# Experts' second bias: four batches in one product with a block table of b2

**Profile.** The page is one execution under the profiler, slowest core; times in us unless marked ns, Lnnn a source line. Parts: engine busy times, 40 slices in busy tenths (PEclk is TensorE's granted clock), DMA queues, the critical chain, the costliest instruction groups (busy, mean ns, idle before and its releaser), DMA issues.

```text
span 384.4 us, 9375 instructions
## 1 busy us (share of the span) xinstructions
PE 326.1 (85%) x3298; PEld 246.0 (64%) x3298; DVE 263.8 (69%) x725; ACT 215.7 (56%) x438; POOL 129.5 (34%) x211
## 2 busy tenths in 40 slices
PE   2575699999989999999999999968988887746755
PEld 0353588887868677767677767757777676423543
DVE  7576667999837854853534444695799999567993
ACT  2235347778775754344333335534767677846883
POOL 7435452234551211011010110125767575421341
PEclk9979559999999999999999999986999999966895
DMA  7748984545158823810370200023455440000111
GB/s 199 165 128 204 214 219 119 179 131 162 35 166 159 131 71 68 169 39 2 79 195 19 41 3 0 11 52 113 130 146 160 132 130 4 3 0 8 29 34 41
DMA packets 60284, 37.39 MB, mean 97 GB/s; under 512 B 46780, under 2 KB 54740, under 8 KB 60244
## 3 DMA queue, kind: packets, MB, share of 16 engines
q1 hardware_dynamic: 51732, 34.15, 35.1%
q10 hardware_dynamic: 8512, 2.71, 3.0%
HBM read 24.60 MB, written 9.44 MB: 89 GB/s over the span
## 4 chain that ended last, share of the span: by engine, by line
PE 61%; DVE 25%; ACT 5%; issue 4%; DMA 3%; ACTq 1%; DVEq 0%
PE ps_ym L1643 15%; PE ps_h L1633 14%; DVE negs L1178 9%; PE ps_s L1016 6%; PE ps_vn L1052 6%; PE ps_e L1034 5%; DMA x_all<-in_x 3%; PE ps_oy L1087 2%; PE ps_oy L1077 2%; DVE gu L1899 2%; DVE negs L1186 2%; PE ps_tf L2038 1%; DVE negs L1189 1%; PE ps_b L1660 1%; PE ps_vn L1062 1%
## 5 line engine op out<-in xcount | busy, mean ns | idle before, releaser
L1178 DVE TENSOR_REDUCE negs<-ps_s 128x8 f32<-128x1024 f32 x64 | 77.7, 1218 | 12.0 <-PE ps_s L1016 11.5
L1263 ACT ACTIVATE probs<-ps_e 128x512 f32<-128x512 f32 x128 | 69.7, 595 | 12.3 <-PE ps_e L1034 10.9
L1552 DVE SCALAR_TENSOR_TENSOR x_all<-ps_ym,c_g,x_all 128x128 f32<-128x128 f32 (+1 forms) x128 | 35.9, 344 | 54.9 <-PE ps_ym L1643 51.4
L1643 PEld LDWEIGHTS ps_ym<-w,hid 128*128 128x128 f32 x512 | 60.7, 192 | 8.2 <-issue 6.5
L1759 ACT ACTIVATE hid<-ps_h,b 128x512 f32<-128x512 f32 x64 | 43.0, 684 | 36.3 <-PE ps_h L1633 35.2
L1643 PE MATMUL ps_ym<-w,hid 128*128 128x128 f32 x512 | 62.5, 276 | 0.0
L1633 PE MATMUL ps_h<-tok_t,w 128*128 128x512 f32 (+1 forms) x128 | 60.6, 596 | 0.0
L1034 PE MATMUL ps_e<-q_rows,k_rows 76*128 76x128 bf16 x512 | 45.9, 230 | 0.8 <-ACT probs L1263 0.4
L1016 PE MATMUL ps_s<-k_rows,q_rows 72*128 72x128 bf16 (+1 forms) x512 | 43.1, 233 | 3.2 <-DVE rest L763 1.9
L1034 PEld LDWEIGHTS ps_e<-q_rows,k_rows 76*128 76x128 bf16 x512 | 36.6, 103 | 5.6 <-issue 2.2
L1016 PEld LDWEIGHTS ps_s<-k_rows,q_rows 72*128 72x128 bf16 (+1 forms) x512 | 34.5, 105 | 6.5 <-issue 5.6
(11 more groups left out here) (221 smaller groups left out, 542.4 us busy)
## 6 DMA issues: line engine op xcount, KB each, us to landing
k_rows<-k_dram SPq DMA_DIRECT2D x32, 288.0 KB
q_rows<-q_dram SPq DMA_DIRECT2D x32, 288.0 KB
k_dram<-parts SPq DMA_DIRECT2D x35, 128.0 KB, 2.7
q_dram<-parts SPq DMA_DIRECT2D x18, 128.0 KB, 2.2
w<-in_w SPq DMA_DIRECT2D x16, 128.0 KB, 2.7
ctx_t<-in_ctx_t SPq DMA_DIRECT2D x4, 256.0 KB, 6.9
out<-x_all SPq DMA_DIRECT2D x16, 64.0 KB, 1.5
x_all<-in_x ACTq DMA_DIRECT2D x1, 768.0 KB, 11.2
```

The lines of the kernel that those rows point to most:

```text
L1178: dve.tensor_reduce(negs[:, b % 2, pair * PAIR:(pair + 1) * PAIR], ps_s[pair][:].rearrange("p n (h k) -> p (n h) k", h=HQ), AX_X, ALU.max, ...
L1263: act.activation(probs[:, s, q, :], ps_e[:, q % 2, :], ACT.Exp, scale=SCALE).then_inc(exp_done, 1)
L1552: dve.scalar_tensor_tensor(out=batch_of(x_all, g * G + j), in0=ps_y[:, e % 2, j * D:(j + 1) * D], scalar=c_g[:, j, e:e + 1], in1=batch_of( ...
L1643: last = pe.matmul(ps_y[:, e % 2, j * D:(j + 1) * D], hid[:, (e % 2) * M + m, j * P:(j + 1) * P], w2[:, e, m, :], start=(m == 0), stop=(m ...
```

**Old kernel.**

| what | value |
|---|---|
| median of 3 runs | 383.7 us (382.02 to 386.95) |
| the profiled execution's own time | 386.15 us |
| its span | 384.4 us |
| mean granted TensorE clock | 0.918 |
| PE busy | 326.1 us (85%) |
| DVE busy | 263.8 us (69%) |
| ACT busy | 215.7 us (56%) |
| POOL busy | 129.5 us (34%) |
| chain that ended last, by engine | PE 61%, DVE 25%, ACT 5%, issue 4%, DMA 3% |

**Reference program.**

```python
# x: (16, 128, 128); 8 experts, hidden 256, top 2
combine = zeros((T, E)).at[arange(T)[:, None], expert_idx].add(routing_weights)
def body(acc, params):
    W1, B1, W2, B2, c = params
    h = gelu(tokens @ W1.T + B1, approximate=False)
    o = h @ W2.T + B2
    return (acc + c[:, None] * o, None)
out, _ = scan(body, zeros_like(tokens), (w1, b1, w2, b2, combine.T))
return x + out.reshape(B, S, D)
```

**Change tried.** The combine weights of a group get 32 columns for each batch instead of 8 (the other 24 stay zero), so that one transpose turns all four batches. Batch j then has its eight weights on partitions 32j to 32j + 7. A table b2_blocks of 128 by 4 by 128 holds b2 at the same partitions in the columns of batch j and zeros elsewhere, so one product gives the bias of the four batches. GpSimd zeroes the table and c_g once, SyncE waits for that and loads b2 four times ahead of the causal rows, and the first bias waits for the eight loads counted by causal_in. The load of b2 among the gate's inputs falls away.

```diff
-                for key in ("gate_w", "norm_w", "b1", "b2"):
+                for key in ("gate_w", "norm_w", "b1"):
...
-                pe.wait_ge(c["causal_in"], 16 * 4)
+                pe.wait_ge(c["causal_in"], 16 * 8)
...
-        c_g, c_t = sb("c_g", [P, G, E], F32), sb("c_t", [E, GT], F32)
+        c_g, c_t = sb("c_g", [P, G, P // G], F32), sb("c_t", [P, P], F32)
+        b2_blocks = sb("b2_blocks", [P, G, D], F32)
...
         def on_sync(sp):
+            sp.wait_ge(rank_ready, 2)
+            for j in range(G):
+                sp.dma_start(b2_blocks[j * (P // G):j * (P // G) + E, j, :], t["b2"]).then_inc(c["causal_in"], 16)
             lay_causal(sp, c)
...
+            pool.memset(b2_blocks[:], 0.0).then_inc(rank_ready, 1)
+            pool.memset(c_g[:], 0.0).then_inc(rank_ready, 1)
             pool.iota(rank_i[:], pattern=[[-1, E]], base=E, channel_multiplier=0).then_inc(rank_ready, 1)
-            pool.wait_ge(rank_ready, 1)
+            pool.wait_ge(rank_ready, 3)
...
-                dve.tensor_copy(c_g[:], comb[:, bass.ds(g * G, G), :]).then_inc(cg_ready, 1)
+                dve.tensor_copy(c_g[:, :, 0:E], comb[:, bass.ds(g * G, G), :]).then_inc(cg_ready, 1)
...
             def turn_weights(g):
-                for j in range(G):
-                    last = pe.transpose(ps_c[0:E, j * P:(j + 1) * P], c_g[:, j, :], ident[:])
-                last.then_inc(ct_done, 1)
+                pe.transpose(ps_c[:, 0:P], c_g[:].rearrange("p j e -> p (j e)"), ident[:]).then_inc(ct_done, 1)
...
             def bias(g):
-                for j in range(G):
-                    last = pe.matmul(ps_b[:, j * D:(j + 1) * D], c_t[:, j * P:(j + 1) * P], b2[:],
-                                     start=True, stop=True)
-                last.then_inc(b_done, 1)
+                if isinstance(g, int) and g == 0:
+                    pe.wait_ge(c["causal_in"], 16 * 8)
+                pe.matmul(ps_b[:], c_t[:], b2_blocks[:].rearrange("p j d -> p (j d)"), start=True, stop=True)\
+                  .then_inc(b_done, 1)
...
-                        act.activation(c_t[:], ps_c[0:E, :], ACT.Copy).then_inc(ct_ready, 1)
+                        act.activation(c_t[:], ps_c[:, 0:P], ACT.Copy).then_inc(ct_ready, 1)
```

More of the change, by code:

```diff
@@ L503, in main_kernel @@
             "gate_w": sb("gate_w", [P, E], F32), "norm_w": sb("norm_w", [P, 1], F32),
-            "b1": sb("b1", [P, E * M], F32), "b2": sb("b2", [E, D], F32),
+            "b1": sb("b1", [P, E * M], F32),
             "weights_in": ctx.enter_context(nc.semaphore("weights_in")),
@@ L1395, in experts @@
     attn_w, ctx_t, w1, w2, ffn_w = c["attn_w"], c["ctx_t"], c["w1"], c["w2"], c["ffn_w"]
-    gate_w, norm_w, b1, b2 = c["gate_w"], c["norm_w"], c["b1"], c["b2"]
+    gate_w, norm_w, b1 = c["gate_w"], c["norm_w"], c["b1"]
     with ExitStack() as ph:
@@ L1494, in on_vector @@
             dve.wait_ge(g_done, NG)
-            dve.wait_ge(rank_ready, 2)
+            dve.wait_ge(rank_ready, 4)
             ch.step(dve.tensor_copy(logits[:].rearrange("p b e -> p (b e)"), ps_g[:, 0:B * E]))
@@ L1675, in on_tensor @@
             pe.wait_ge(c["ot_ready"][0], B)
-            pe.wait_ge(c["gate_in"], 16 * 4)
+            pe.wait_ge(c["gate_in"], 16 * 3)
             gate(0)
@@ L1762, in on_scalar @@
             yield
-            act.wait_ge(c["gate_in"], 16 * 4)
+            act.wait_ge(c["gate_in"], 16 * 3)
             copy_tokens(0)
```

**After the run.** New time over old: 0.9945, so faster.

The changed kernel took 382.55 us (median of 22 runs, 379.15 to 384.49); the kernel before, run beside it, took 384.31 us (median of 22, 381.80 to 387.64). The ratio is 0.9945, 95% interval 0.9926 to 0.9964: by it the change saves 2.1 us, between 1.4 and 2.8 (the two medians alone lie 1.8 us apart). The profiled execution took 383.99 us.

A forecast was written before the change was run, and what follows sets the result against it. It took TensorE to bound the chain from 130 to 252 us. Savings of 0.33, 0.22 and 0.19 us made 0.74 a group, 3.0 in all, or 2.2 with an exposed load; 383.7 less 2.8 gave 380.9 us, range 378.6 to 384.0.

The forecast's parts named there:

- the same three terms: In each of four expert groups: transpose 0.33, bias product 0.22, next out product 0.19 us saved; 3.0 us in all.
- One transpose for four: Weight transposes on TensorE, per group: one should cost about a quarter of 0.44 us, 0.11; 0.33 us saved.
- The doubt that a lone transpose would expose a weight load: At each group's single 128-column transpose: its own weight load exposed, 0.2 us less saved a group, 2.2 us in all.
- One wide product: Bias on TensorE, per group: 512 columns run as two passes, 0.86 us instead of 1.08; 0.22 us saved.
- The out product behind the bias: Out product after each group's bias: 1.98 us against 1.79, put down to 8-row bias operands; 0.19 us saved.
- The additions do not hold TensorE in the experts: Memsets and four loads (1.9 us of issue) before the causal rows: first bias keeps about 2 us of slack.
- what it takes from TensorE there should come off the end: Chain from 130 to 252 us, almost wholly TensorE's: time saved there should shorten the whole kernel, 2.8 us.

**Why the prediction was right, and where its sum was too large.**

The changed kernel took 382.55 us against 384.31 before, ratio 0.9945 (0.9926 to 0.9964), by which 2.1 us are saved. Forecast were 380.9 us, 2.8 less than the 383.7 then known, in a range of 378.6 to 384.0, and no change beyond 2%.

- **The main cause.** TensorE holds the chain through the experts, and there it has less to do. From the first transpose of the weights to the last out product (the stretch) the traces show 118.70 us before and 115.76 after: 2.94 us. The forecast had 3.0 from the same three terms.
- **One transpose for four: 0.33 us a group forecast, 0.33 measured** (0.44 to 0.11; 0.27 in the first group). With the transpose done four times over, the stretch grew by 1.32 us again. The doubt that a lone transpose would expose a weight load, 0.2 us a group, did not come true: the out product behind it stays at 1.79 us.
- **One wide product: 0.22 us a group forecast, 0.22 measured** (1.08 to 0.86). The forecast read it from a product that has both, full height and two passes. With the bias in four pieces again, eight passes of full height, it took 0.89 us: 0.19 of the 0.22 come from the height and 0.03 from the number of passes.
- **The out product behind the bias: 0.19 us forecast, 0.20 measured** (1.98 to 1.78), and its reason, the 8-row operands, held: behind the four full-height pieces it took 1.79. So of the 0.42 us that bias and next product lost, 0.38 came from the 8 rows and 0.04 from the number of pieces.
- **The additions do not hold TensorE in the experts: right.** The memsets took 0.53 and 0.22 us and were over before SyncE needed them; the four loads cost its queue 1.34 us (1.9 forecast); the first bias did not wait. The absolute sums of the feed-forward weights on VectorE slipped by 0.5 us (138.8 to 139.3; up to 1.9 forecast) and held TensorE nowhere. With the additions alone in the kernel before, the stretch was 118.72 us.
- **The step that failed: "what it takes from TensorE there should come off the end".** The sum was sized at 2.8 us and 2.1 arrived, 1.4 to 2.8; as the interval just reaches the forecast, it is the traces and not the times that show the loss. The forecast looked for the price of the added loads in the experts only. The traces show a give-back 50 us later, in the second attention. There SyncE stores the last group's queries in three parts, and stands until the third has landed: the next entry of its queue came 3.30 us after the store's issue, against 2.15 before. All that it lays behind that comes later, and TensorE waits 0.63 and 0.74 us for rows of q. The first wait only takes the place of one for VectorE; at the second the lead over the kernel before falls from 3.08 to 2.20 us. Over the whole place 0.76 us are lost, and 2.94 less 0.76 is 2.18.
- **How far that is shown.** Five traces have the table's loads and that store at its old place. In all five the chain runs over the landing (2.85 to 3.37 us) and over a load behind it, and three batches there take 14.4 to 15.0 us. In the kernel before, and in both kernels with that part stored one batch earlier, it does not, and they take 13.9. With the part stored earlier the changed kernel's ratio is 0.9927, and the same edit in the kernel before is worth nothing that shows (0.9995). With the additions alone in the kernel before, two such waits appear (0.2 and 0.6 us), ratio 1.0027. So the place and its price are shown, by one trace of each kernel; the whole times do not settle it by themselves, for these intervals are 0.6 to 0.7% wide, and none excludes 2.1 us.
- **What stays open** is why the part landed 1.15 us sooner in the kernel before, and whether that landing varies from one execution to the next. That the added loads bring the loss about is argued from this alone: the five traces with them have it, and the one without them, with the store at the same place, does not. The guess that the added loads move a stop of about 0.4 us within SyncE's queue fell: with the table loaded from ScalarE's queue the stop was back in its place, and the next entry still came 2.86 us after the store (ratio 0.9920).
- **Of the distance to 380.9 us** 0.6 us lies in the start: the kernel before has a median of 384.31 in 22 runs, against 383.7 in the three runs that the forecast began from.

**What to carry to other kernels.**

Here small products of 8 rows among full-height ones cost more than their columns. Padding the operands to 128 rows with zeros, so that one product and one transpose replace four of each, took 2.94 us off a stretch that TensorE bounds; 0.38 of the 0.42 us that bias and next product saved per group came from the height alone. Read such a cost from the instruction behind it too (1.98 against 1.78 us), not only from its own. When loads are added to a queue, follow that queue beyond the stage that they are added to: here it served a wait with little slack in the next stage, and there 0.76 us of the saving were lost, though whether and how the loads bring that about was not found.

**What the runs showed of the hardware.**

- Between full-height products a full-height weight load started early: the first of the bias 0.24 us after the load ahead of it and 0.59 us before the hidden product let go of the chain (169.62 against 170.21 us), and so in every group. A load of 8 rows behind a full-height product did not: it started 0.76 us after the load ahead of it, 0.07 us before that product's end (171.73 against 171.80). Nor did the full-height load behind 8-row products (172.81 against 172.89). Bias and next product each held the chain 0.19 us longer, as long as one weight load (187 to 190 ns); that the late loads are those 0.19 us is argued from this agreement.
- The Trainium skill, in "TensorE: Matmul & The Clock Gate", section "The mechanism" of its Part 3, says in its list that a weight load overlaps products in flight "only when row_grp differs", and ahead of that list that one into "the background weight buffer" is pulled ahead too. The trace agrees with the second alone: the load of the bias, of all 128 rows, ran at 169.62 to 169.81 us under a hidden product of all 128 rows that the chain holds until 170.21. What did not overlap was the change of height.
- The same page of the Trainium skill, in "Why this matters for your kernels", has a single product of 32 rows take the time of one of 128. The trace agrees for 8 rows: a pass of 128 columns took 270 ns with 8 rows and 275 ns with 128 (medians). The price of the low height was in the loads around it.
- Four loads of 4 KB held SyncE's queue for 1.34 us when they stood ahead of the causal rows, and ScalarE's queue, some 5 us later in the same stage while the causal rows were moving, for 4.93 us.
